# An LSTM and a spiking layer in one kernel: i and g in one activation, one wait ahead of h, f turned into PSUM, and another order of the first loads

## Chip, cores and metric

One Trainium2 chip (trn2), one NeuronCore. The metric is the device time of one execution in microseconds (us). The engines are named as the profile names them: PE is TensorE (PEld its weight loads), DVE VectorE, ACT ScalarE, POOL GpSimd, SP SyncE.

## What is computed

Two recurrent layers over 1024 time steps, for 2 sequences of 256 features each, in fp32. `x` is [2, 1024, 256]; the first layer is an LSTM, the second a layer of spiking units.

```
a = x_t @ Wx + b + h @ Wh                     # 4 gates of 256
i, f, o = sigmoid(...); g = tanh(...)
c = f * c + i * g;  h = o * tanh(c)           # h0 = cond, c0 = 0
y_t = x_t + h
u = a_ * (u - s) + (1 - a_) * (y_t @ W.T + s @ Vz);  s = (u > 1)
out_t = y_t + s
```

Neither layer can be done for several steps at once: h of a step needs h of the step before, and s needs s of the step before. The spiking layer can lag behind the LSTM.

## The kernel before

**Layout.** The 256 units lie as 4 groups of 64; a group sits on 32 partitions, in 2 halves, so that one tile of 128 partitions by 2 halves by 2 sequences (`KB` = 4 numbers a partition) holds a state. The four gates are formed in four PSUM banks. For f and i the product has the batch on the partitions (`product`, L199: 8 matmuls, each two passes, so 16 in the trace), and DVE turns the result with a 32x32 transposition (L321 for f into `ft` in SBUF, L323 for i into `it_ps` in the bank `unit_ps`). For g and o the product has the units on the partitions already (`product_unit`, L209: 16 matmuls, 32 in the trace) and needs no turn.

**Sigmoid by tanh.** h and c are kept doubled, so sigmoid(a) becomes (1 + tanh(a/2)) / 2 with a scale of 0.25 in the activation; g needs a scale of 0.5. In a step ACT makes five activations, in this order: tf from `ft` (L403), i from `it_ps` (L406), g from `g_ps` (L409), o (L412), and tanh of c (L415). DVE makes (1 + tf) * c/2 into `scan_add` (L329), then one `tensor_tensor_scan` (L333) that combines it with i and g to the new c, then h = (1 + to) * tanh(c) (L350), then c/2 for the next step (L356).

**Order of the work.** Every engine has its own instruction list, written out by hand, and semaphores between them. The steps go in chunks of 4 (`STEPS`). PE does in a step: f, i, g, o from h; then the product of the spiking layer (`pe_rec`, `rec_ps`); then a share of the next chunk's input products (`pe_next`: `gi_ps`, `yfo_ps`) or, in step 0 of a chunk, the input product of the spiking layer (`pe_y`). Step 3 has one idle matmul (L247) in front of `rec_ps`. DVE does in a step, behind h: c/2, then `dve_spike` (rec turned L301, u L311, spikes L314), then the turns of f and i of the next step. Between scan and h, steps 1, 2 and 3 each have one more turn (wy, g_next, o_next, all L301). The spiking layer lags 5 steps (`LAG`) behind. At the end of a chunk ACT copies the sums of input product and bias into the four banks (L418 to L425), and PE waits for each of these copies in step 0 (`f_set`, `i_set`, `g_set`, `o_set`). In step 3 h is written twice, once for the next step and once, into slot 4, for the output (L350, L353).

**Semaphores.** A chunk loop keeps its values in registers; a `REGISTER_ALU` makes the value for a wait. Of two waits in front of one instruction, the trace shows one on the instruction and the other as an instruction of its own. h waits for `o_ready` and `tanh_ready`; the second stands by itself, as L348.

```
            dve.wait_ge(o_ready, t + 1)
            dve.wait_ge(tanh_ready, t + 1)
```

**Loops.** PE and POOL loop over single chunks, ACT over 8, DVE over 12.

**Start.** SP loads x, wx and wh, then, when both matrices have landed, alpha, v, noteye, eye and wt. ACT's queue loads five small tensors (cond, alpha, and the bias in three forms). PE does 14 idle matmuls (L640), then the first seeds (`pe_first_seeds`), which add the bias by a matmul with `bias_row`, doubled by ACT (L595).

## Time and profile before

| | |
|---|---|
| median of 3 runs | 2105.0 us (2104.1 to 2105.99) |
| the profiled execution | 2107.55 us |
| its span (first to last instruction) | 2105.0 us |
| PE busy | 1880.0 us, 89% |
| DVE busy | 1668.1 us, 79% |
| ACT busy | 1037.0 us, 49% |
| POOL busy | 958.2 us, 46% |
| granted TensorE clock, mean | 0.991 |
| DMA | 8.80 MB, mean 4 GB/s |

The span is 1024 steps in a row, each of about 2 us, behind a start of some 20 us. Busy shares say little about such a kernel: what counts is the chain from one h to the next, which passes over PE, DVE and ACT. The way to read it is the timeline of one chunk in the middle, engine by engine, where a row gives start and duration in us, and what the engine waited for in brackets.

### The profile page before, as it was taken

The page shows a single profiled execution, that of the slowest core. Times are in us where ns is not written, and L with a number is a line of the kernel's source. Part 1 is how long each engine was busy: PE and PEld are TensorE (multiplying, and loading weights), DVE is VectorE, ACT ScalarE, POOL GpSimd, SP SyncE. Part 2 cuts the span into 40 slices and gives each one's busy share as a digit, 9 for nine tenths or more (in the row PEclk, how much of TensorE's full clock was granted, in tenths as well). Part 3 has the DMA queues.
Part 4 walks back from the last instruction along what each step waited for, and adds up shares of the span by engine and source line. Part 5 has one row for each costly group of instructions (what it writes and reads, how often), then busy time and mean ns, then how long its engine had stood idle before and what let it go on. Part 6 is the DMA issues. An engine that isn't in the chain of part 4 may idle for free. (4 is left out here: it accounts for less than half of the span.)

```text
span 2105.0 us, 311959 instructions
## 1 busy us (share of the span) xinstructions
PE 1880.0 (89%) x135610; PEld 1640.4 (78%) x135610; DVE 1668.1 (79%) x10258; ACT 1037.0 (49%) x6659; POOL 958.2 (46%) x4368
## 2 busy tenths in 40 slices
PE   6998898989898998989898989989898989899987
PEld 5777777777777777777777777778777777777776
DVE  2888788888888888888888888888888878788887
ACT  2555454545454544545454545454454545454554
POOL 2444444444444444444444444444444444444444
PEclk7999999999999999999999999999999999999999
DMA  2000000000000000000000000000000000000000
GB/s 67 3 3 2 3 2 3 2 3 2 3 3 3 3 3 3 3 3 3 3 2 3 2 3 2 3 3 3 2 3 3 3 3 3 3 2 3 2 3 3
DMA packets 75597, 8.80 MB, mean 4 GB/s; under 512 B 74433, under 2 KB 74689, under 8 KB 75202
## 3 DMA queue, kind: packets, MB, share of 16 engines
q1 hardware_dynamic: 74880, 7.51, 2.6%
q14 instruction: 130, 1.06, 0.2%
q8 instruction: 9, 0.15, 0.0%
q10 hardware_dynamic: 578, 0.08, 0.0%
HBM read 5.46 MB, written 2.10 MB: 4 GB/s over the span
## 5 line engine op out<-in xcount | busy, mean ns | idle before, releaser
L199 PE MATMUL f_ps<-wh_sb,h_pad 128*8 128x64 f32 x16384 | 421.8, 220 | 147.3 <-DVE h_pad L350 133.8
L403 ACT ACTIVATE tf<-ft 128x4 f32<-128x4 f32 x1024 | 210.7, 206 | 608.5 <-DVE ft L321 608.5
L209 PE MATMUL o_ps<-h_pad,wh_sb 128*32 128x2 f32 x32768 | 484.3, 174 | 7.4 <-issue 7.4
L199 PE MATMUL rec_ps<-v_sb,spikes 128*2 128x64 f32 x16400 | 463.2, 219 | 5.2 <-DVE spikes L314 4.0
L209 PE MATMUL g_ps<-h_pad,wh_sb 128*32 128x2 f32 x32768 | 466.3, 172 | 1.0 <-issue 1.0
L199 PEld LDWEIGHTS f_ps<-wh_sb,h_pad 128*8 128x8 f32 x16384 | 245.0, 89 | 262.0 <-DVE h_pad L350 241.0
L209 PEld LDWEIGHTS g_ps<-h_pad,wh_sb 128*32 128x32 f32 x32768 | 432.0, 111 | 1.0 <-issue 1.0
L199 PE MATMUL i_ps<-wh_sb,h_pad 128*8 128x64 f32 x16384 | 418.9, 220 | 0.0
L209 PEld LDWEIGHTS o_ps<-h_pad,wh_sb 128*32 128x32 f32 x32768 | 398.4, 108 | 7.8 <-issue 7.8
L431 POOL TENSOR_TENSOR decay<-u,a_unit 128x4 f32<-128x4 f32 x1024 | 204.1, 199 | 206.2 <-DVE u L311 206.1
L350 DVE SCALAR_TENSOR_TENSOR h_pad<-to,unit_ps 128x4 f32<-128x4 f32 x1024 | 162.2, 158 | 159.6 <-ACT unit_ps L415 120.0
L199 PEld LDWEIGHTS i_ps<-wh_sb,h_pad 128*8 128x8 f32 x16384 | 286.2, 90 | 0.0
L241 PE MATMUL gi_ps<-wx_sb,x_seed 128*8 128x64 f32 x8192 | 258.8, 220 | 24.9
L321 DVE STREAM_TRANSPOSE ft<-f_ps 128x64 f32<-128x64 f32 x1024 | 255.9, 250 | 29.0 <-PE f_ps L199 15.0
L199 PEld LDWEIGHTS rec_ps<-v_sb,spikes 128*2 128x2 f32 x16400 | 257.0, 83 | 27.7 <-DVE spikes L314 5.0
L437 POOL TENSOR_TENSOR drive<-decay,wy 128x4 f32<-128x4 f32 x1024 | 206.8, 202 | 142.4 <-DVE wy L301 82.2
L323 DVE STREAM_TRANSPOSE unit_ps<-i_ps 128x64 f32<-128x64 f32 x1024 | 260.5, 254 | 1.2 <-PE i_ps L199 1.1
L333 DVE TENSOR_TENSOR_SCAN unit_ps<-scan_mul,scan_add 128x12 f32<-128x12 f32 x1024 | 197.5, 193 | 76.3 <-ACT scan_mul L409 3.0
L301 DVE STREAM_TRANSPOSE rec<-rec_ps 128x64 f32<-128x64 f32 x1024 | 248.4, 243 | 7.9 <-PE rec_ps L199 4.3
L241 PE MATMUL yfo_ps<-wx_sb,x_seed 128*8 128x64 f32 x8192 | 210.5, 220 | 27.6 <-DVE wy L301 9.5
L329 DVE SCALAR_TENSOR_TENSOR scan_add<-tf,c_half 128x4 f32<-128x4 f32 x1024 | 169.6, 166 | 74.8 <-ACT tf L403 0.2
L412 ACT ACTIVATE to<-o_ps 128x4 f32<-128x4 f32 x1024 | 177.7, 174 | 52.7 <-PE o_ps L209 9.9
(83 smaller groups left out, 2730.7 us busy)
## 6 DMA issues: line engine op xcount, KB each, us to landing
x_load<-x SPq DMA_DIRECT2D x257, 8.0 KB, 1.6
out<-out_unit SPq DMA_DIRECT2D x256, 8.0 KB, 1.4
wx_sb<-wx SPq DMA_DIRECT2D x1, 1024.0 KB, 5.4
wh_sb<-wh SPq DMA_DIRECT2D x1, 1024.0 KB, 7.8
v_sb<-v SPq DMA_DIRECT2D x1, 256.0 KB, 4.1
noteye_sb<-noteye SPq DMA_DIRECT2D x1, 256.0 KB, 4.3
eye_sb<-eye SPq DMA_DIRECT2D x1, 256.0 KB, 4.5
wt_sb<-wt SPq DMA_DIRECT2D x1, 256.0 KB, 5.7
```

Source lines behind the costliest of these rows:

```text
L199: last = nc.tensor.matmul(ps[C * j:C * j + rows, 0:HB], left(k), w[:, k, lo:lo + HB], start=start and k == 0, stop=k == HALVES - 1, skip_g ...
L209: last = nc.tensor.matmul(ps[C * j:C * (j + 1), m, cols], w[:, k, lo:lo + C], right(k), start=False, stop=k == HALVES - 1, skip_group_chec ...
L241: last = nc.tensor.matmul(ps[C * j:C * j + ROWS, 0:HB], x_seed[:, k, :], cols, start=k == 0, stop=k == HALVES - 1, skip_group_check=True)
L301: return nc.vector.transpose(unit.rearrange("p k r -> p (k r)"), ps[:, 0:HALVES * C])
L321: nc.vector.transpose(ft[:, :], f_ps[:, 0:HB]).then_inc(ft_ready, 1)
L323: nc.vector.transpose(it_ps, i_ps[:, 0:HB]).then_inc(it_ready, 1)
L329: nc.vector.scalar_tensor_tensor(out=scan_add[:, :, 2], in0=tf[:, :], scalar=1.0, in1=c_half[:, :], op0=ALU.add, op1=ALU.mult).then_inc(sc ...
L333: nc.vector.tensor_tensor_scan(scan_flat, scan_mul[:, :, :].rearrange("p m s -> p (m s)"), scan_add[:, :, :].rearrange("p m s -> p (m s)") ...
L403: nc.scalar.activation(by_half(tf[:, :]), batch_rows(ft[:, :]), ACT.Tanh, scale=0.25).then_inc(forget_parts, 1)
L412: nc.scalar.activation(by_half(to[:, :]), o_ps[:, :, lo:hi], ACT.Tanh, scale=0.25).then_inc(o_ready, 1)
L431: nc.gpsimd.tensor_tensor(decay[:, :], u[:, :], a_unit[:, :], ALU.mult).then_inc(decay_ready, 1)
L437: nc.gpsimd.tensor_tensor(by_half(drive[:, :]), by_half(decay[:, :]), wy[:, :, BATCH * slot:BATCH * (slot + 1)], ALU.add).then_inc(u_parts, 1)
```

## The change

- g's weights (in `wx_sb` and `wh_sb`) are doubled by ACT at the start, and its bias is taken four times, so g needs the same scale of 0.25 as i. The banks of i's turn and of g become one tensor of two banks, `pair_ps`, and one activation reads 2 x 4 numbers from both banks and writes both inputs of the scan, which now lie in one tile, `scan_in`. It waits for one semaphore, `ig_parts`, that DVE's turn of i and PE's g product raise.
- h waits for one semaphore, `h_parts`, which both o's and c's activations raise. It is written once a step, into slot s + 1; step 0 reads slot 4 (`last_h`), and POOL's y waits for `h_ready`.
- f is turned into PSUM, in the bank of `rec_ps`. So PE waits for `forget_parts` (tf is read) in front of what it writes into that bank.
- The waits of the three turns between scan and h stand in front of (1 + tf) * c/2.
- Start: the small tensors come in one load; alpha's row comes on ACT's queue; eye, v, noteye, wt are loaded once wx has landed, behind x of chunk 1; 25 idle matmuls in place of 14; the first seeds have no bias matmul, DVE adds the bias to the banks; POOL's preparation of v is split around its other early work.

```diff
-WARM_UPS, WARM_SEEDS, WARM_COLS = 14, 4, 512
+WARM_UPS, WARM_SEEDS, WARM_COLS = 25, 4, 512
...
-        scan_mul = sb("scan_mul", [128, KB, 3])
-        scan_add = sb("scan_add", [128, KB, 3])
+
+        scan_in = sb("scan_in", [128, 2, HALVES + 1, BATCH, 3])
+        scan_line = scan_in[:, :, :, :, :].rearrange("p n k b s -> p (n k b s)")
+        add_line, mul_line = (scan_line[:, lo:lo + 3 * KB] for lo in (1, 3 * (KB + BATCH)))
+        scan_add, scan_mul = (a.rearrange("p (m s) -> p m s", s=3) for a in (add_line, mul_line))
+        ig_tanh = scan_in[:, :, 0:HALVES, :, 2]
 
...
-        f_ps, i_ps, o_bank, g_bank = bank("f_ps"), bank("i_ps"), bank("o_ps"), bank("g_ps")
-        unit_ps = bank("unit_ps")
+        f_ps, i_ps, o_bank = bank("f_ps"), bank("i_ps"), bank("o_ps")
+
+        pair_ps = ctx.enter_context(nc.psum_tensor("pair_ps", [128, 2, 512], F32))
+        unit_ps, g_bank = pair_ps[:, 0], pair_ps[:, 1]
         it_ps, c_tanh = unit_ps[:, 0:HB], unit_ps[:, 2 * HB:2 * HB + KB]
+        ig_ps = pair_ps[:, :, 0:HB].rearrange("p n (k r) -> p n k r", r=C)
         scan_flat = unit_ps[:, HB:HB + 3 * KB]
         scan = scan_flat.rearrange("p (m s) -> p m s", s=3)
-        g_ps, o_ps = (b[:, 0:HALVES * ROWS].rearrange("p (k r) -> p k r", r=ROWS) for b in (g_bank, o_bank))
+        g_ps, o_ps = (b[:, 0:HALVES * C].rearrange("p (k r) -> p k r", r=C)[:, :, 0:ROWS] for b in (g_bank, o_bank))
+
         rec_ps = bank("rec_ps")
+        ft_ps = rec_ps[:, HB:2 * HB]
...
+        def last_h(s):
+
+            return s if s else STEPS
...
-            for ps, gate in ((f_ps, F), (i_ps, I)):
-                for j in range(GROUPS):
-                    nc.tensor.matmul(ps[C * j:C * j + ROWS, 0:HB], ones[:, :],
-                                     bias_row[:, gate + HB * j:gate + HB * (j + 1)],
-                                     start=True, stop=False, skip_group_check=True)
-                product(ps, ROWS, lambda k: x_seed[:, k, :], wx_sb, False, gate)
-            for ps, gate in ((g_ps, G), (o_ps, O)):
-                for m in range(HALVES):
-                    for j in range(GROUPS):
-                        lo = gate + 128 * m + C * j
-                        nc.tensor.matmul(ps[C * j:C * (j + 1), m, :], bias_row[:, lo:lo + C], ones[:, :],
-                                         start=m == 0, stop=False, skip_group_check=True)
-                last = product_unit(ps, lambda k: x_seed[:, k, :], wx_sb, gate, slice(0, ROWS))
-            last.then_inc(first_seeded, 1)
+            product(f_ps, ROWS, lambda k: x_seed[:, k, :], wx_sb, True, F).then_inc(first_seeded, 1)
+            product(i_ps, ROWS, lambda k: x_seed[:, k, :], wx_sb, True, I).then_inc(first_seeded, 1)
+            product_unit(o_ps, lambda k: x_seed[:, k, :], wx_sb, O, slice(0, ROWS), True).then_inc(first_seeded, 1)
+            pe.wait_ge(g_doubled, 1)
+            product_unit(g_ps, lambda k: x_seed[:, k, :], wx_sb, G, slice(0, ROWS), True).then_inc(first_seeded, 1)
...
-        def pe_rec(pe, s, vv, zeros=0):
+        def pe_rec(pe, s, vv, zeros=0, lstm=True):
 
             pe.wait_ge(s_ready, vv + 1 + EARLY)
+            if lstm:
+
+                pe.wait_ge(forget_parts, 2 * (vv + LAG + 1))
             pe_zeros(zeros)
             product(rec_ps, BATCH, lambda k: spikes[:, k, (s - 2) % STEPS, :], v_sb, True).then_inc(rec_summed, 1)
 
         def pe_lstm(pe, t0, s, first=False):
 
-            t, at = t0 + s, BATCH * s
-            new = s == 0 and not first
+            t, at, slot = t0 + s, BATCH * s, last_h(s)
+
+            def gate_set(signal, n):
+
+                if first and s == 0:
+                    pe.wait_ge(first_set, n)
+                elif s == 0:
+                    pe.wait_ge(signal, t0)
+
             pe.wait_ge(h_ready, t + 1)
-            if new:
-                pe.wait_ge(f_set, t0)
-            product(f_ps, ROWS, lambda k: h_left(s, k, at), wh_sb, False, F).then_inc(f_summed, 1)
-            if new:
-                pe.wait_ge(i_set, t0)
-            product(i_ps, ROWS, lambda k: h_left(s, k, at), wh_sb, False, I).then_inc(i_summed, 1)
-            if new:
-                pe.wait_ge(g_set, t0)
-            product_unit(g_ps, lambda k: h_of(s)[:, k, :], wh_sb, G, slice(at, at + BATCH)).then_inc(g_summed, 1)
-            if new:
-                pe.wait_ge(o_set, t0)
-            product_unit(o_ps, lambda k: h_of(s)[:, k, :], wh_sb, O, slice(at, at + BATCH)).then_inc(o_summed, 1)
+            gate_set(f_set, 1)
+            product(f_ps, ROWS, lambda k: h_left(slot, k, at), wh_sb, False, F).then_inc(f_summed, 1)
+            gate_set(i_set, 2)
+            product(i_ps, ROWS, lambda k: h_left(slot, k, at), wh_sb, False, I).then_inc(i_summed, 1)
+            if first and s == 0:
+                pe.wait_ge(g_doubled, 2)
+            gate_set(g_set, 4)
+            product_unit(g_ps, lambda k: h_of(slot)[:, k, :], wh_sb, G, slice(at, at + BATCH)).then_inc(ig_parts, 1)
+            gate_set(o_set, 3)
+            product_unit(o_ps, lambda k: h_of(slot)[:, k, :], wh_sb, O, slice(at, at + BATCH)).then_inc(o_summed, 1)
...
             dve.wait_ge(f_summed, t + 1)
-            nc.vector.transpose(ft[:, :], f_ps[:, 0:HB]).then_inc(ft_ready, 1)
+            nc.vector.transpose(ft_ps, f_ps[:, 0:HB]).then_inc(ft_ready, 1)
             dve.wait_ge(i_summed, t + 1)
-            nc.vector.transpose(it_ps, i_ps[:, 0:HB]).then_inc(it_ready, 1)
+            nc.vector.transpose(it_ps, i_ps[:, 0:HB]).then_inc(ig_parts, 1)
             if spiking and s == 0:
 
                 dve.wait_ge(y_ready, t)
+
+            if spiking and s == 1:
+                dve.wait_ge(wy_summed, t0)
+            if s == 2:
+                dve.wait_ge(g_multiplied, t0 + STEPS)
+                dve.wait_ge(g_set, t0)
+            if s == 3:
+                dve.wait_ge(o_multiplied, t0 + STEPS)
+                dve.wait_ge(o_set, t0)
 
             dve.wait_ge(forget_parts, 2 * (t + 1))
             nc.vector.scalar_tensor_tensor(out=scan_add[:, :, 2], in0=tf[:, :], scalar=1.0, in1=c_half[:, :],
                                            op0=ALU.add, op1=ALU.mult).then_inc(scan_parts, 1)
 
-            dve.wait_ge(scan_parts, 3 * (t + 1))
-            nc.vector.tensor_tensor_scan(scan_flat, scan_mul[:, :, :].rearrange("p m s -> p (m s)"),
-                                         scan_add[:, :, :].rearrange("p m s -> p (m s)"),
+            dve.wait_ge(scan_parts, 2 * (t + 1))
+            nc.vector.tensor_tensor_scan(scan_flat, mul_line, add_line,
                                          0.0, ALU.mult, ALU.add).then_inc(c_ready, 1)
 
             if spiking and s == 1:
-                dve_wy(dve, t0)
+                turn_wy()
             if s == 2:
-                dve.wait_ge(g_multiplied, t0 + STEPS)
-                dve.wait_ge(g_set, t0)
                 turn(g_next[:, :, :], gi_ps).then_inc(g_turned, STEPS)
             if s == 3:
-                dve.wait_ge(o_multiplied, t0 + STEPS)
-                dve.wait_ge(o_set, t0)
                 turn(o_next[:, :, :], yfo_ps).then_inc(o_turned, STEPS)
-            dve.wait_ge(o_ready, t + 1)
-            dve.wait_ge(tanh_ready, t + 1)
-
-            nc.vector.scalar_tensor_tensor(out=h_of((s + 1) % STEPS), in0=gate_o, scalar=1.0,
-                                           in1=by_half(c_tanh), op0=ALU.add, op1=ALU.mult).then_inc(h_ready, 1)
-            if s == STEPS - 1:
-                nc.vector.scalar_tensor_tensor(out=h_of(STEPS), in0=gate_o, scalar=1.0,
-                                               in1=by_half(c_tanh), op0=ALU.add,
-                                               op1=ALU.mult).then_inc(h_kept, STEPS)
+
+            dve.wait_ge(h_parts, 2 * (t + 1))
+            nc.vector.scalar_tensor_tensor(out=h_of(s + 1), in0=gate_o, scalar=1.0, in1=by_half(c_tanh),
+                                           op0=ALU.add, op1=ALU.mult).then_inc(h_ready, 1)
             nc.vector.tensor_scalar(c_half[:, :], scan[:, :, 2], 0.5, None, ALU.mult).then_inc(forget_parts, 1)
...
                 act.wait_ge(ft_ready, t + 1)
-                nc.scalar.activation(by_half(tf[:, :]), batch_rows(ft[:, :]),
+                nc.scalar.activation(by_half(tf[:, :]), batch_rows(ft_ps),
                                      ACT.Tanh, scale=0.25).then_inc(forget_parts, 1)
-                act.wait_ge(it_ready, t + 1)
-                nc.scalar.activation(by_half(scan_add[:, :, 1]), batch_rows(it_ps),
-                                     ACT.Tanh, scale=0.25).then_inc(scan_parts, 1)
-                act.wait_ge(g_summed, t + 1)
-                nc.scalar.activation(by_half(scan_mul[:, :, 2]), g_ps[:, :, lo:hi],
-                                     ACT.Tanh, scale=0.5).then_inc(scan_parts, 1)
+
+                act.wait_ge(ig_parts, 2 * (t + 1))
+                nc.scalar.activation(ig_tanh, ig_ps[:, :, :, lo:hi], ACT.Tanh, scale=0.25).then_inc(scan_parts, 1)
                 act.wait_ge(o_summed, t + 1)
                 nc.scalar.activation(by_half(to[:, :]), o_ps[:, :, lo:hi],
-                                     ACT.Tanh, scale=0.25).then_inc(o_ready, 1)
+                                     ACT.Tanh, scale=0.25).then_inc(h_parts, 1)
                 act.wait_ge(c_ready, t + 1)
-                nc.scalar.activation(c_tanh, scan[:, :, 2], ACT.Tanh, scale=0.5).then_inc(tanh_ready, 1)
+                nc.scalar.activation(c_tanh, scan[:, :, 2], ACT.Tanh, scale=0.5).then_inc(h_parts, 1)
...
-            act.wait_ge(o_ready, t0 + STEPS)
+            act.wait_ge(h_parts, 2 * (t0 + STEPS) - 1)
...
-            pool.wait_ge(h_kept, t0)
+            pool.wait_ge(h_ready, t0 + 1)
...
             load_matrix(wh_sb, wh, wh_in)
-
-            sp.wait_ge(first_in, 16)
-            sp.wait_ge(wh_in, 16)
-            sp.dma_start(a_row[:, :], alpha_row.to_broadcast([128, HID])).then_inc(weights_in, 16)
-            for dst, src in ((v_sb, v), (noteye_sb, noteye), (eye_sb, eye), (wt_sb, wt)):
-                load_matrix(dst, src, weights_in)
             sp.wait_ge(x_doubled, STEPS)
             load_x(1)
+
+            sp.wait_ge(first_in, 16)
+            load_matrix(eye_sb, eye, eye_in)
+            for dst, src in ((v_sb, v), (noteye_sb, noteye)):
+                load_matrix(dst, src, v_in)
+            load_matrix(wt_sb, wt, wt_in)
...
-            act.dma_start(cond_sb[:, :], cond).then_inc(cond_in, 16)
-            act.dma_start(a_raw[:, :], alpha_unit).then_inc(cond_in, 16)
-            act.dma_start(bias_row[:, :], bias).then_inc(bias_in, 16)
-            act.dma_start(bias_fi[:, :, :].rearrange("p n c -> p (n c)"), bias_lines).then_inc(bias_in, 16)
-            act.dma_start(bias_go[:, :, :].rearrange("p n k -> p (n k)"), bias_units).then_inc(bias_in, 16)
+            act.dma_start(small_sb[:, :], small).then_inc(small_in, 16)
+            act.dma_start(a_row[:, :], alpha_row.to_broadcast([128, HID])).then_inc(alpha_in, 16)
...
-            act.wait_ge(bias_in, 16 * 3)
-            nc.scalar.activation(bias_row[:, :], bias_row[:, :], ACT.Copy, scale=2.0).then_inc(bias_doubled, 1)
+
+            for signal, w in ((first_in, wx_sb), (wh_in, wh_sb)):
+                act.wait_ge(signal, 16)
+                nc.scalar.activation(w[:, :, G:G + HID], w[:, :, G:G + HID], ACT.Copy, scale=2.0).then_inc(g_doubled, 1)
...
+            for n, (ps, gate) in enumerate(((f_ps, 0), (i_ps, 1))):
+                dve.wait_ge(first_seeded, n + 1)
+                nc.vector.scalar_tensor_tensor(out=ps[:, 0:HB], in0=raw_fi[:, gate, :], scalar=2.0, in1=ps[:, 0:HB],
+                                               op0=ALU.mult, op1=ALU.add).then_inc(first_set, 1)
+            for n, (ps, gate, times) in enumerate(((o_ps, 1, 2.0), (g_ps, 0, 4.0))):
+                dve.wait_ge(first_seeded, n + 3)
+                nc.vector.scalar_tensor_tensor(
+                    out=ps, in0=raw_go[:, gate, :].unsqueeze(2).to_broadcast([128, HALVES, ROWS]), scalar=times,
+                    in1=ps, op0=ALU.mult, op1=ALU.add).then_inc(first_set, 1)
...
                 pe_lstm(pe, 0, s, True)
+                pe.wait_ge(forget_parts, 2 * (s + 1))
                 pe_zeros((3, 2, 1, 3)[s])
```

The places where the instruction lists differ, as built. First DVE, in its loop, one step that has the turn of wy between scan and h. `ft` and `unit_ps` are the turned f and i before; in the list of the change they lie in `rec_ps` and `pair_ps`. Before:

```order
L320 REGISTER_ALU
L321 STREAM_TRANSPOSE ft<-f_ps 128x64 [waits f_summed]
L323 STREAM_TRANSPOSE unit_ps<-i_ps 128x64 [waits i_summed]
L328 REGISTER_ALU
L329 SCALAR_TENSOR_TENSOR scan_add<-tf,c_half 128x4 [waits forget_parts]
L332 REGISTER_ALU
L333 SCALAR_TENSOR_TENSOR unit_ps<-scan_mul,scan_add 128x12 [waits scan_parts]
L301 STREAM_TRANSPOSE wy<-yfo_ps 128x64 [waits wy_summed]
L350 SCALAR_TENSOR_TENSOR h_pad<-to,unit_ps 128x2x2 [waits tanh_ready,o_ready]
L356 TENSOR_SCALAR c_half<-unit_ps 128x4
```

With the change:

```order
L336 REGISTER_ALU
L337 STREAM_TRANSPOSE rec_ps<-f_ps 128x64 [waits f_summed]
L339 STREAM_TRANSPOSE pair_ps<-i_ps 128x64 [waits i_summed]
L353 REGISTER_ALU [waits wy_summed]
L354 SCALAR_TENSOR_TENSOR scan_in<-tf,c_half 128x4 [waits forget_parts]
L358 SCALAR_TENSOR_TENSOR pair_ps<-scan_in 128x12 [waits scan_parts]
L318 STREAM_TRANSPOSE wy<-yfo_ps 128x64
L369 SCALAR_TENSOR_TENSOR h_pad<-to,pair_ps 128x2x2 [waits h_parts]
L371 TENSOR_SCALAR c_half<-pair_ps 128x4
```

h has one wait in place of two, the wait for wy has moved onto the register instruction ahead of the tf product, and the register instruction ahead of the scan is gone.

Second PE, in its loop, the end of a step's gates and what follows (a step without the idle matmul). Before:

```order
L209 MATMUL g_ps<-h_pad,wh_sb 32x2 x16
L209 MATMUL o_ps<-h_pad,wh_sb 32x2 x16
L276 REGISTER_ALU
L199 MATMUL rec_ps<-v_sb,spikes 2x64 [waits s_ready]
L199 MATMUL rec_ps<-v_sb,spikes 2x64 x7
```

With the change:

```order
L226 MATMUL pair_ps<-h_pad,wh_sb 32x2 x16
L226 MATMUL o_ps<-h_pad,wh_sb 32x2 x16
L285 REGISTER_ALU
L288 REGISTER_ALU [waits s_ready]
L216 MATMUL rec_ps<-v_sb,spikes 2x64 [waits forget_parts]
L216 MATMUL rec_ps<-v_sb,spikes 2x64 x7
```

One register instruction more stands ahead of the product, and the product waits for tf as well as for the spikes.

## Rows read from the trace of the kernel before

**Rows 1.** Timeline of DVE, one chunk: start us, duration us, instruction.

```profile
1001.19 0.16 DVE L350 SCALAR_TENSOR_TENSOR h_pad<-to,unit_ps 128x4 f32<-128x4 f32 x1 [0.29 <-ACT unit_ps L415]
...
1002.11 0.27 DVE L323 STREAM_TRANSPOSE unit_ps<-i_ps 128x64 f32<-128x64 f32 x1
1002.44 0.16 DVE L329 SCALAR_TENSOR_TENSOR scan_add<-tf,c_half 128x4 f32<-128x4 f32 x1
1002.68 0.19 DVE L333 TENSOR_TENSOR_SCAN unit_ps<-scan_mul,scan_add 128x12 f32<-128x12 f32 x1
1002.78 0.23 DVE L301 STREAM_TRANSPOSE wy<-yfo_ps 128x64 f32<-128x64 f32 x1
1003.17 0.16 DVE L350 SCALAR_TENSOR_TENSOR h_pad<-to,unit_ps 128x4 f32<-128x4 f32 x1 [0.15 <-ACT unit_ps L415]
...
1004.65 0.19 DVE L333 TENSOR_TENSOR_SCAN unit_ps<-scan_mul,scan_add 128x12 f32<-128x12 f32 x1
1004.86 0.25 DVE L301 STREAM_TRANSPOSE g_next<-gi_ps 128x64 f32<-128x64 f32 x1
1005.14 0.16 DVE L350 SCALAR_TENSOR_TENSOR h_pad<-to,unit_ps 128x4 f32<-128x4 f32 x1
...
1007.14 0.16 DVE L350 SCALAR_TENSOR_TENSOR h_pad<-to,unit_ps 128x4 f32<-128x4 f32 x1
1007.22 0.15 DVE L353 SCALAR_TENSOR_TENSOR h_pad<-to,unit_ps 128x4 f32<-128x4 f32 x1
...
1008.45 0.17 DVE L329 SCALAR_TENSOR_TENSOR scan_add<-tf,c_half 128x4 f32<-128x4 f32 x1
1008.65 0.20 DVE L333 TENSOR_TENSOR_SCAN unit_ps<-scan_mul,scan_add 128x12 f32<-128x12 f32 x1
1009.14 0.16 DVE L350 SCALAR_TENSOR_TENSOR h_pad<-to,unit_ps 128x4 f32<-128x4 f32 x1 [0.29 <-ACT unit_ps L415]
```

**Rows 2.** Timeline of ACT, the same chunk.

```profile
1002.20 0.21 ACT L403 ACTIVATE tf<-ft 128x4 f32<-128x4 f32 x1 [1.11 <-DVE ft L321]
1002.41 0.17 ACT L406 ACTIVATE scan_add<-unit_ps 128x4 f32<-128x4 f32 x1
1002.48 0.17 ACT L409 ACTIVATE scan_mul<-g_ps 128x4 f32<-128x4 f32 x1
...
1002.91 0.16 ACT L415 ACTIVATE unit_ps<-unit_ps 128x4 f32<-128x4 f32 x1
...
1006.95 0.23 ACT L418 ACTIVATE f_ps<-f_next 128x64 f32<-128x64 f32 x1
```

**Rows 3.** Timeline of PE, the same chunk.

```profile
1001.63 0.41 PE L199 MATMUL i_ps<-wh_sb,h_pad 128*8 128x64 f32 x16
...
1005.16 0.41 PE L241 MATMUL gi_ps<-wx_sb,x_seed 128*8 128x64 f32 x16
1005.39 0.41 PE L199 MATMUL f_ps<-wh_sb,h_pad 128*8 128x64 f32 x16
...
1007.36 0.41 PE L199 MATMUL f_ps<-wh_sb,h_pad 128*8 128x64 f32 x16 [0.34 <-DVE h_pad L350]
```

**Rows 4.** Groups of ACT's instructions by form, 60 us to 2095: busy us, mean ns.

```profile
L403 ACT ACTIVATE tf<-ft 128x4 f32<-128x4 f32 x1011 | 208.1, 206 | 591.7 <-DVE ft L321 591.7
L406 ACT ACTIVATE scan_add<-unit_ps 128x4 f32<-128x4 f32 x1011 | 177.6, 176 | 9.1
```

**Rows 5.** The waits that stand by themselves at line 348: ns min/median/max, first, last.

```profile
L348 DVEq EVENT_SEMAPHORE  x1024: 21/21/21, 19.5 to 2094.6; - x171
```

**Rows 6.** Timeline of all engines at the start.

```profile
9.53 0.33 SPq L520 DMA_DIRECT2D a_row<-alpha_row  x1
...
11.08 0.40 PE L218 MATMUL f_ps<-bias_row,ones 1*8 1x64 f32 x8 [5.32 <-ACT bias_row L595]
...
15.28 0.40 PE L199 MATMUL f_ps<-wh_sb,h_pad 128*8 128x64 f32 x6
...
22.77 0.28 PE L209 MATMUL o_ps<-h_pad,wh_sb 128*32 128x2 f32 x13 [1.94 <-issue]
```

98 lines of the change are left out of this document (50 added, 48 removed).

## The prediction

> **What bounds the kernel now.** The shares of busy time in the table say PE 89% and DVE 79%, but neither is the bound: each waits in every step. Line 348 stands once ahead of each h, so the mean step is (2094.6 - 19.5) / 1023 = 2.03 us [rows 5]. I read the timeline of one chunk in the middle, first DVE [rows 1], then what ACT and PE did at the moments when DVE waited [rows 2, 3]. The four steps from h at 1001.19 to h at 1009.14 take 1.98, 1.97, 2.00 and 2.00, 7.95 in all [rows 1]. (The mean is higher because the first steps and some at loop branches are longer; I leave those as they are.)
>
> In such a step the chain is this. h starts at 1001.19; PE has the i product from 1001.63, and its end is 1002.04 [rows 3]. DVE turns i from 1002.11 to 1002.38 [rows 1]; ACT takes i at 1002.41 and g at 1002.48, which ends at 1002.65 [rows 2]. The scan runs from 1002.68 to 1002.87 [rows 1], tanh of c from 1002.91 to 1003.07 [rows 2], and h starts at 1003.17 [rows 1]. Beside it runs f: tf is ready at 1002.41 [rows 2], and (1 + tf) * c/2 ends at 1002.60 [rows 1], 0.08 before the scan. So the turn of i, two activations, scan, tanh and h set the step; the reader should see that every link follows the one before it by 0.03 to 0.04, except two: g, which starts 0.07 behind i, and h, which starts 0.10 behind the end of tanh.
>
> **h's wait.** The 0.10 is an ordinary hand-over of 0.03 (as from g to the scan) and 0.07 for the wait of line 348, which stands as an instruction of its own in all 1024 steps and starts only when tanh is done [rows 5]. With one semaphore for o and c the wait sits on h itself. Gain 0.07 in each step, 0.28 a chunk. In three steps a turn stands between scan and h; its waits go ahead of the tf product, where DVE has 0.06 of idle time behind the turn of i. A turn starts 0.10 behind the scan (wy, 1002.78) and takes 0.25 at most, the new h comes 0.42 behind the scan's start (0.19 + 0.04 + 0.16 + 0.03): it is no obstacle.
>
> **One activation for i and g.** g's start 0.07 behind i goes. The new activation has 8 numbers a partition in place of 4, over two banks. No row has that form. The nearest rows are 4 numbers from PSUM at 0.176 [rows 4] and 64 into PSUM at 0.23 (f_ps) [rows 2]; 8 lie close to the first, I take 0.18. At the far end stands the time that the two spend together, 1002.41 to 1002.65, 0.24 [rows 2]. So it ends 0.18 behind 1002.41, at 1002.59, where g ended at 1002.65: gain 0.06. The Trainium skill (ScalarE: Activation LUTs, Rules for kernel authors) prices an activation's elements at about 0.83 ns each; that is an estimate of 3 ns for four more, and the gain by it would be the same 0.06.
>
> This gain counts only if the other branch into the scan keeps up. (1 + tf) * c/2 ends at 1002.60 and hands over in 0.03, so it would hold the scan at 1002.63 and only 0.05 would be gained.
>
> **f turned into PSUM.** ACT takes 0.206 for tf from SBUF, and 0.176 for i from PSUM, in the same form [rows 4]; tf will take 0.18, and this branch is ready 0.03 earlier, at 1002.57. It then doesn't hold the scan. Bounds: 0 and 0.03. DVE's turn takes 0.23 to 0.25 into SBUF (wy, g_next) and 0.27 into PSUM (i) [rows 1], so it costs between 0 and 0.04 here, and its own overlap with the turn of i can hide it. What speaks against it in the Trainium skill is VectorE: DVE Perf Modes, Specifications: VectorE sits closer to SBUF, ScalarE closer to PSUM. The rule makes DVE's part dearer and ACT's cheaper, and the rows agree on both sides; by the whole 0.04 this branch would be ready at 1002.61, 0.02 behind the new activation, and the sum 20 us worse. I leave the term at nothing, since the turn of i starts only when its product is done (1002.11, 0.07 behind it), so its 0.27 may hold some waiting; the other case is a rival below.
>
> **PE's new waits.** The register instruction and the wait for tf stand in front of the `rec_ps` product, and behind them the input products of PE's queue. tf ends at about 1002.38, and `rec_ps` started later than that before. Its result is wanted a step later, behind c/2. I cost it at nothing; its cover is PE's idle time in front of the next f product. In the third step there is no such cover now: the `gi_ps` product starts at 1005.16, and f at 1005.39, 0.25 behind h, where it is 0.22 otherwise (1007.36 less 1007.14) [rows 1, 3]. The turn of g_next starts 0.21 behind the scan (1004.65, 1004.86), where wy's starts 0.10 behind (1002.68, 1002.78) [rows 1]. With its waits moved ahead it gains this 0.11 beside the 0.06 of the scan, 0.17 against h's 0.13, so `gi_ps` is out of the way and the 0.03 goes. Gain 0.03 a chunk.
>
> **h written once.** The second write takes DVE 0.07 a chunk (1007.22, then c/2) [rows 1]. In the step behind it the scan starts 1.51 behind h (1008.65), and 0.03 behind the end of the tf product (1008.62): here f's branch is what holds it. With the write gone, this step is like the others up to the scan: 1.51 becomes 1.49, and with the merged activation 1.43. I count 0.06 for the merge as in the others and 0.02 for the write.
>
> **The chunk's first step gives some back.** The copy of f's bank starts at 1006.95 and ends at 1007.18 [rows 2], 0.04 behind h's start; PE needs it before f at 1007.36 [rows 3]. h will come 0.07 earlier against ACT's queue, so the copy ends 0.11 behind it, and with the 0.18 that lay between copy and f at most, f starts 0.29 behind h, 0.07 late. PE's loop branch is done by 1007.36 at the latest, so it bounds the delay at 0.13, what h gains. Bounds: 0 and 0.13. Since h, not the copy, released f there (its row names h), I take 0.03.
>
> **The sum.** A chunk: 0.28 + 4 x 0.06 + 0.03 + 0.02 - 0.03 = 0.54. From the first fast steps on there are about 254 chunks: 137 us. Then the start. The first seeds wait until 11.08 for the bias row from ACT, and the first f product of h starts at 15.28 [rows 6]. Both big matrices have landed at 9.53, when SP goes on [rows 6]. Without bias row and bias products the seeds start at about 8, when 25 idle products are through, and f at about 11: gain 4; ends 0 and 5.8 (15.28 less 9.53). Preparing v earlier on POOL hides behind PE's first steps, and so does doubling g's weights. Sum: 2105.0 of span less 137 less 4 is 1964. The profiled execution took 2107.55 for this span, 2.5 above the median of 2105.0; the median after is then the same 1964, by 2105.0 less 141.
>
> **Rivals.**
> - *f's branch holds the scan.* If tf from PSUM still takes 0.206, or the turn takes 0.04 more, the scan gains less by 0.02 a step: 1964 + 20 = 1984. For it: only 0.02 lie between the two branches, and the turn of i, into PSUM, takes 0.27 [rows 1]. Against it: four numbers from PSUM take 0.176 [rows 4].
> - *PE comes late at the chunk's head.* The loop branch and the wait for f's copy have no cover when h comes earlier; f of the first step is 0.13 late in place of 0.03: 254 x 0.10 = 25, so 1989. For it: DVE's h came 0.22 before f there, and nothing shows how long PE had been ready. Against it: f's row names h as what released it [rows 3].
> - *Merging gives nothing.* The activation over two banks takes the 0.24 that the two took. Then 254 x 0.24 = 61 come back: 2025.
> - *The change doesn't do what it says for h.* If the 0.10 is the way from ACT's write to DVE and not line 348, it stays: 254 x 0.28 = 71, so 2035. Against it: 0.03 from ACT to the scan, 1024 waits at line 348 that each start behind tanh [rows 5].
> - *Slower: PE's loop no longer fits what PE holds of its instructions.* The loop's body has a few register instructions more. In the first pass of its code PE stands still for 1.94 us in front of the o products with no wait that the profile shows [rows 6]; one such pause in each pass would cost 1.94 a chunk against 0.54 gained: 1964 + 254 x 1.94 = 2457. It decides from 0.54 a chunk on. Against it: the body grows by a few in over 500.
>
> **Chances and numbers.** Forecast 0.58; f's branch 0.13; PE at the head 0.12; no gain by merging 0.06; h's wait stays 0.06; slower 0.05. The predicted time is the forecast's 1964. The range has to hold the first three cases (0.83): below, an activation of 0.17 in place of 0.18 (-10), the start's 5.8 (-2) and no loss at the head (-8) together give 1944, and one will hardly have all, so 1948; above, 1989 and some of f's branch: 1998. A change of 0.2% (4 us) is about what a measurement of this kernel can tell from none. Faster 0.93, same 0.02, slower 0.05.
>
> **What would show it.** In the profile after, three steps of a chunk take 1.84 to 1.85, the one behind a chunk's last h 1.88; no wait by itself stands between tanh and h, and h starts 0.03 behind tanh's end; one activation of about 0.18 starts 0.03 behind the turn of i; tf takes 0.18; f starts 0.22 behind h in the third step also. The forecast is wrong if the scan follows the tf product and not the activation, if the f product of a chunk's first step starts more than 0.25 behind h, or if PE has pauses that no wait explains.

## The result, and the profile after

The changed kernel takes 1973.94 us (median of 4 runs, 1972.66 to 1976.04) where the kernel before takes 2105.09 beside it: a ratio of 0.9378, 95% interval 0.9362 to 0.9394. The forecast was 1964. The profiled execution took 1973.86 for a span of 1972.1.

First the timeline of DVE in one chunk after (start us, duration us, engine, line, instruction). It answers to [rows 1].

```profile
1003.13 0.16 DVE L369 SCALAR_TENSOR_TENSOR h_pad<-to,pair_ps 128x4 f32<-128x4 f32 x1 [0.22 <-ACT pair_ps L428]
...
1004.05 0.27 DVE L339 STREAM_TRANSPOSE pair_ps<-i_ps 128x64 f32<-128x64 f32 x1
1004.36 0.17 DVE L354 SCALAR_TENSOR_TENSOR scan_in<-tf,c_half 128x4 f32<-128x4 f32 x1
1004.56 0.19 DVE L358 TENSOR_TENSOR_SCAN pair_ps<-scan_in 128x12 f32<-128x12 f32 x1
1004.66 0.23 DVE L318 STREAM_TRANSPOSE wy<-yfo_ps 128x64 f32<-128x64 f32 x1
1004.98 0.16 DVE L369 SCALAR_TENSOR_TENSOR h_pad<-to,pair_ps 128x4 f32<-128x4 f32 x1
...
1006.41 0.23 DVE L358 TENSOR_TENSOR_SCAN pair_ps<-scan_in 128x12 f32<-128x12 f32 x1
1006.55 0.22 DVE L318 STREAM_TRANSPOSE g_next<-gi_ps 128x64 f32<-128x64 f32 x1
1006.86 0.16 DVE L369 SCALAR_TENSOR_TENSOR h_pad<-to,pair_ps 128x4 f32<-128x4 f32 x1
...
1008.29 0.23 DVE L358 TENSOR_TENSOR_SCAN pair_ps<-scan_in 128x12 f32<-128x12 f32 x1
...
1008.74 0.16 DVE L369 SCALAR_TENSOR_TENSOR h_pad<-to,pair_ps 128x4 f32<-128x4 f32 x1
...
1010.20 0.19 DVE L358 TENSOR_TENSOR_SCAN pair_ps<-scan_in 128x12 f32<-128x12 f32 x1
1010.61 0.16 DVE L369 SCALAR_TENSOR_TENSOR h_pad<-to,pair_ps 128x4 f32<-128x4 f32 x1 [0.23 <-ACT pair_ps L428]
```

The timeline of ACT in the same chunk, against [rows 2]:

```profile
1004.15 0.17 ACT L419 ACTIVATE tf<-rec_ps 128x4 f32<-128x4 f32 x1 [1.05 <-DVE rec_ps L337]
1004.35 0.18 ACT L423 ACTIVATE scan_in<-pair_ps 128x8 f32<-128x8 f32 x1
...
1004.79 0.16 ACT L428 ACTIVATE pair_ps<-pair_ps 128x4 f32<-128x4 f32 x1
...
1008.62 0.23 ACT L431 ACTIVATE f_ps<-f_next 128x64 f32<-128x64 f32 x1
```

And PE, against [rows 3]:

```profile
1006.83 0.41 PE L250 MATMUL gi_ps<-wx_sb,x_seed 128*8 128x64 f32 x16
1007.07 0.41 PE L216 MATMUL f_ps<-wh_sb,h_pad 128*8 128x64 f32 x16
...
1008.99 0.41 PE L216 MATMUL f_ps<-wh_sb,h_pad 128*8 128x64 f32 x16 [0.25 <-DVE h_pad L369]
```

The steps take 1.85, 1.88, 1.88 and 1.87. No wait stands between tanh and h, and h starts 0.03 behind tanh's end (1004.79 + 0.16, 1004.98). One activation of 0.18 takes i and g. In the third step f starts 0.21 behind h (1006.86, 1007.07), in the chunk's first 0.25 (1008.74, 1008.99). All of this was forecast, but for the steps themselves: three were to take 1.84 to 1.85, and only one does. In the two that take 1.88 there is one thing that the forecast did not have: **the scan takes 0.23 in the two steps with the turns of g_next and o_next**, and 0.19 in the others.

POOL, which the forecast left out of the chain, shows why. The timeline of POOL in the same two steps:

```profile
1006.39 0.20 POOL L450 TENSOR_TENSOR drive<-decay,wy 128x4 f32<-128x4 f32 x1
...
1008.28 0.20 POOL L450 TENSOR_TENSOR drive<-decay,wy 128x4 f32<-128x4 f32 x1
```

Each long scan starts 0.01 to 0.02 behind a `drive`, and ends 0.04 behind its end (medians over the run: 0.012 and 0.037). The groups of DVE's and ACT's instructions by form, 60 us to the end (busy us, mean ns), answer to [rows 4]:

```profile
L358 DVE TENSOR_TENSOR_SCAN pair_ps<-scan_in 128x12 f32<-128x12 f32 x1007 | 210.0, 209 | 49.3
L423 ACT ACTIVATE scan_in<-pair_ps 128x8 f32<-128x8 f32 x1006 | 182.1, 181 | 38.0 <-DVE pair_ps L339 4.7
L419 ACT ACTIVATE tf<-rec_ps 128x4 f32<-128x4 f32 x1006 | 174.2, 173 | 521.7 <-DVE rec_ps L337 521.7
L337 DVE STREAM_TRANSPOSE rec_ps<-f_ps 128x64 f32<-128x64 f32 x1006 | 265.4, 264 | 12.4 <-issue 12.4
```

The mean scan is 209 ns. In the kernel before, 60 us to 2095, the same group has 192:

```profile
L333 DVE TENSOR_TENSOR_SCAN unit_ps<-scan_mul,scan_add 128x12 f32<-128x12 f32 x1011 | 194.4, 192 | 72.9
```

For all that follows I took the starts of all h of each profile and, for each of a chunk's four steps, the median over the run in ns. What a run has beyond its medians I call its **pauses**. Each ratio is to runs of the kernel before that were made beside it.

| kernel | four steps | chunk | pauses from step 16 on | ratio to before (95%) |
|---|---|---|---|---|
| before | 1973, 1974, 2003, 2000 | 7950 | 26 us | 1 |
| after | 1845, 1881, 1880, 1872 | 7478 | 20 us | 0.9378 (0.9362-0.9394) |
| h waits twice | 1916, 1922, 1913, 1958 | 7709 | 44 us | 0.9743 (0.9729-0.9758) |
| two activations | 1904, 1905, 1904, 1953 | 7666 | 18 us | 0.9576 (0.9562-0.9591) |
| f in SBUF | 1862, 1883, 1883, 1871 | 7499 | 21 us | 0.9394 (0.9380-0.9409) |
| h written twice | 1844, 1880, 1880, 1953 | 7557 | 13 us | 0.9440 (0.9427-0.9453) |
| turns wait late | 1844, 1880, 1909, 1871 | 7504 | 21 us | 0.9418 (0.9404-0.9433) |
| before, h on one semaphore | 1905, 1904, 2005, 1969 | 7783 | 23 us | 0.9776 (0.9761-0.9791) |
| decay and drive first | 1846, 1888, 1887, 1871 | 7492 | 20 us | 0.9381 (0.9368-0.9394) |
| decay first | 1847, 1846, 1845, 1875 | 7413 | 21 us | 0.9302 (0.9289-0.9315) |
| f's copy early | 1846, 1880, 1880, 1846 | 7452 | 21 us | 0.9350 (0.9337-0.9363) |
| both of these | 1845, 1846, 1842, 1846 | 7379 | 22 us | 0.9276 (0.9263-0.9288) |
| both, and an idle write | 1845, 1845, 1845, 1846 | 7381 | 16 us | 0.9233 (0.9220-0.9245) |
| decay first, f in SBUF | 1860, 1860, 1847, 1872 | 7439 | 21 us | 0.9347 (0.9334-0.9360) |

From before to after: 252 chunks by 0.472 are 119 us, the pauses 6. The first h starts at 13.5 in place of 19.5, 6.0 earlier, and the first 16 steps give 2.6 more; the end takes 0.6 back. In all 133, the difference of the spans.

### The profile page after: what moved, and what is told of

The parts are those of the page before. It is cut to its first block and busy times, and to the rows that moved or that the text cites. A ratio compares the mean times of both kernels' runs of the same rounds, so it can differ in the third digit from the quotient of the medians.

```text
span 1972.1 us, 310622 instructions
## 1 busy us (share of the span) xinstructions
PE 1879.1 (95%) x135573; PEld 1689.5 (86%) x135573; DVE 1645.8 (83%) x10006; ACT 950.7 (48%) x5636; POOL 952.2 (48%) x4368
## 5 line engine op out<-in xcount | busy, mean ns | idle before, releaser
L226 PE MATMUL pair_ps<-h_pad,wh_sb 128*32 128x2 f32 x32768 | 465.6, 172 | 0.0
L419 ACT ACTIVATE tf<-rec_ps 128x4 f32<-128x4 f32 x1024 | 177.3, 173 | 538.5 <-DVE rec_ps L337 538.5
L226 PEld LDWEIGHTS pair_ps<-h_pad,wh_sb 128*32 128x32 f32 x32768 | 431.3, 111 | 0.2 <-ACT wh_sb L610 0.2
L216 PEld LDWEIGHTS rec_ps<-v_sb,spikes 128*2 128x2 f32 x16400 | 248.6, 83 | 81.5 <-ACT tf L419 12.3
L337 DVE STREAM_TRANSPOSE rec_ps<-f_ps 128x64 f32<-128x64 f32 x1024 | 270.2, 264 | 25.4 <-issue 13.1
L339 DVE STREAM_TRANSPOSE pair_ps<-i_ps 128x64 f32<-128x64 f32 x1024 | 270.9, 265 | 3.6 <-PE i_ps L216 0.8
L369 DVE SCALAR_TENSOR_TENSOR h_pad<-to,pair_ps 128x4 f32<-128x4 f32 x1024 | 163.2, 159 | 122.6 <-ACT pair_ps L428 57.9
L358 DVE TENSOR_TENSOR_SCAN pair_ps<-scan_in 128x12 f32<-128x12 f32 x1024 | 214.2, 209 | 50.8 <-ACT scan_in L423 1.0
L423 ACT ACTIVATE scan_in<-pair_ps 128x8 f32<-128x8 f32 x1024 | 185.4, 181 | 40.4 <-DVE pair_ps L339 5.0
```

Of the source, the lines that this page charges most:

```text
L216: last = nc.tensor.matmul(ps[C * j:C * j + rows, 0:HB], left(k), w[:, k, lo:lo + HB], start=start and k == 0, stop=k == HALVES - 1, skip_g ...
L226: last = nc.tensor.matmul(ps[C * j:C * (j + 1), m, cols], w[:, k, lo:lo + C], right(k), start=start and m == 0 and k == 0, stop=k == HALVE ...
L337: nc.vector.transpose(ft_ps, f_ps[:, 0:HB]).then_inc(ft_ready, 1)
L339: nc.vector.transpose(it_ps, i_ps[:, 0:HB]).then_inc(ig_parts, 1)
L358: nc.vector.tensor_tensor_scan(scan_flat, mul_line, add_line, 0.0, ALU.mult, ALU.add).then_inc(c_ready, 1)
L419: nc.scalar.activation(by_half(tf[:, :]), batch_rows(ft_ps), ACT.Tanh, scale=0.25).then_inc(forget_parts, 1)
```

## Experiments

My theory was: h's own wait cost 0.07 a step, the second activation 0.06, f's copy at a chunk's head 0.03 a chunk, and POOL's `drive` lengthens two scans by 0.035 each, which is what the forecast lacked. The rival for the last was that the turn behind the scan, or PE's writes, did it. Differences in us between kernels are differences of the ratios times 2105.

**1. h on two semaphores.**

```diff
-            dve.wait_ge(h_parts, 2 * (t + 1))
+            dve.wait_ge(o_ready, t + 1)
+            dve.wait_ge(tanh_ready, t + 1)
```

> The change, but h waits again for o and for c on two semaphores, so that one wait stands as an instruction of its own ahead of h. Theory (h's own wait cost 0.07 us in each step): h starts 0.10 behind the end of tanh again, all else alike, and the time is 1974 + 254 x 4 x 0.06 to 0.07 = 2035 to 2045. Rival (the 0.07 was the way from ACT to DVE, or is hidden behind another link now): h stays 0.03 behind tanh, or the time moves by under 20 us. A second thing to see: with h 0.07 later the POOL work meets the scan at another phase, so the scan of the two steps in which it takes 0.227 may change too.

77 us slower, above the range of 61 to 71. The wait is back as an instruction of its own; line 370, its waits (ns min/median/max, first, last):

```profile
L370 DVEq EVENT_SEMAPHORE  x1024: 21/21/21, 13.2 to 2043.0; - x171
```

The first step grows by 0.071. The second and third grow by 0.041 and 0.033, since their scans are back at 0.19: `drive` now starts 0.08 before the scan. That is the theory's 0.07 less the 0.035. In the fourth two other POOL instructions meet the tf product and the scan (0.197 and 0.203), so 0.086. This makes 58 us. The pauses are 24 more: DVE stands still at five places in 48 steps in place of three. Together that is 82, where the spans differ by 81 and the ratios by 77. So the size was off because code that is one instruction longer in each step pauses elsewhere and more often.

**2. Two activations behind the one wait.**

```diff
-                nc.scalar.activation(ig_tanh, ig_ps[:, :, :, lo:hi], ...).then_inc(scan_parts, 1)
+                nc.scalar.activation(ig_tanh[:, 0], ig_ps[:, 0, :, lo:hi], ...)
+                nc.scalar.activation(ig_tanh[:, 1], ig_ps[:, 1, :, lo:hi], ...).then_inc(scan_parts, 1)
```

> The change, but i and g go through two activations, both behind the one wait for both parts. Theory (merging gained one activation's share): two activations of 0.176 issued back to back end 0.06 to 0.07 later than the one of 0.18, so 254 x 4 x 0.06 to 0.07 = 61 to 71 us slower, 2035 to 2045. If the lengthened scans (0.227 in two steps of a chunk) come from the moment at which POOL's drive starts against the scan, the scan comes 0.06 later and they go back to 0.19, which gives 254 x 2 x 0.035 = 18 back: 2017 to 2027. Rival (merging gave nothing, the gain came from elsewhere): under 15 us.

42 us slower (0.0198), 1 under the 43 to 53 that the theory had for its case with `drive`. The steps grow by 0.059, 0.024, 0.024 and 0.081. The scan starts 0.06 later in each and takes 0.192 in the first three, `drive` being 0.07 ahead of it: 0.059 less 0.035 is 0.024. In the fourth it meets POOL's `decay` (0.026 behind its start) and takes 0.213. By the first three steps merging is worth 0.06, and the cost of POOL moves with the phase.

**3. decay and drive ahead of the bias sums.**

```diff
-            if more:
-                pool_rows_bias(pool, f_next, 0, f_taken, f_next_ready, t0)
             pool_decay(pool, t0 - STEPS + 1)
             pool_drive(pool, 1, t0 - STEPS + 1)
             if more:
+                pool_rows_bias(pool, f_next, 0, f_taken, f_next_ready, t0)
```

The same was done for slot 2 and `i_next`.

> The change, but in the steps of slots 1 and 2 POOL computes decay and drive ahead of the bias sums of f_next and i_next, so that drive is over, or nearly so, when the scan starts. Theory (the scan takes 0.227 in place of 0.192 in two steps of a chunk because POOL's two-input operation starts within 0.02 of it): the scan takes 0.19 in all four steps, 254 x 2 x 0.035 = 18 us less, 1956, if the later bias sums do not make a copy at the chunk's head late. Rival (the scan is longer because of the turn behind it, or of what PE writes): 0.227 stays and the time is within 3 us of 1974.

Nothing gained (0.9381), and neither theory as written: the scan is at 0.19 in all steps, but the tf product took what it gave. Timeline of DVE, then of POOL, in the step of the turn of g_next:

```profile
1009.56 0.21 DVE L354 SCALAR_TENSOR_TENSOR scan_in<-tf,c_half 128x4 f32<-128x4 f32 x1
1009.80 0.19 DVE L358 TENSOR_TENSOR_SCAN pair_ps<-scan_in 128x12 f32<-128x12 f32 x1
```

```profile
1009.27 0.20 POOL L450 TENSOR_TENSOR drive<-decay,wy 128x4 f32<-128x4 f32 x1
1009.43 0.32 POOL L471 TENSOR_TENSOR f_next<-f_next,bias_fi 128x64 f32<-128x64 f32 x1
```

The bias sum now runs from 1009.43 to 1009.75 and the tf product ends at 1009.77, 0.02 behind it (medians: 0.209 in this step, 0.240 in the next, where 0.166 is usual). The turn and PE had not changed, so the rival fell; a POOL instruction beside either DVE instruction does it.

**4. decay first, drive behind the bias sum.**

```diff
+            pool_decay(pool, t0 - STEPS + 1)
             if more:
                 pool_rows_bias(pool, f_next, 0, f_taken, f_next_ready, t0)
-            pool_decay(pool, t0 - STEPS + 1)
             pool_drive(pool, 1, t0 - STEPS + 1)
```

The same was done for slot 2.

> The change, but POOL computes decay of slots 1 and 2 ahead of the bias sums of f_next and i_next, and drive behind them. The run in which both decay and drive went ahead gave nothing: the scan was back at 0.192 in all steps, but the tf product of the two steps took 0.209 and 0.240 in place of 0.166, since the bias sum then ran beside it. Theory (a two-input operation of DVE whose operands are in SBUF ends no earlier than 0.02 to 0.04 behind a POOL operation that started up to 0.05 before it): now drive runs from about 1.14 to 1.34 behind h, the tf product from 1.23 to 1.39, the scan from 1.43 to 1.62, so that neither is held. Scan 0.192 and tf product 0.166 in all four steps, 254 x 2 x 0.035 = 18 us less than the change: ratio 0.929 to 0.930 where the change has 0.938. Rival (any POOL work beside DVE costs it the same, wherever it lies): the tf product gets longer by 0.03 to 0.04 and the time is within 4 us of the change.

16 us faster than the change, by the ratios and by the medians (0.065 a chunk); 13.5 by the spans, as among other things the first h comes 0.95 later. DVE, then POOL, in that step:

```profile
1000.26 0.17 DVE L354 SCALAR_TENSOR_TENSOR scan_in<-tf,c_half 128x4 f32<-128x4 f32 x1
1000.46 0.19 DVE L358 TENSOR_TENSOR_SCAN pair_ps<-scan_in 128x12 f32<-128x12 f32 x1
```

```profile
999.89 0.32 POOL L471 TENSOR_TENSOR f_next<-f_next,bias_fi 128x64 f32<-128x64 f32 x1
1000.17 0.20 POOL L450 TENSOR_TENSOR drive<-decay,wy 128x4 f32<-128x4 f32 x1
```

`drive` ends at 1000.37, before the scan starts, and before the tf product ends by itself. The second and third steps fall to 1846 and 1845, the forecast's 1.84 to 1.85. Only the order of POOL's instructions differs from the change, so the cause is shown.

**5. f's copy early**, ahead of o's activation in the chunk's last step, and both edits together.

```diff
+                if s == STEPS - 1:
+                    act.wait_ge(f_next_ready, t0 + STEPS)
+                    nc.scalar.activation(f_ps[:, 0:HB], f_next[:, :], ACT.Copy).then_inc(f_set, STEPS)
                 act.wait_ge(o_summed, t + 1)
```

The lines behind the loop go.

> The change, but ACT's copy of f_next into f's bank comes ahead of o's activation in the chunk's last step instead of behind tanh of c. Theory (the copy, 0.11 to 0.12 behind h, is what makes f of a chunk's first step start 0.25 behind h in place of 0.216): f starts at 0.216, the step behind a chunk's last h takes 1.845 in place of 1.872, 254 x 0.03 = 7 to 8 us less than the change: ratio 0.934. It costs if the copy holds up o's activation and so h: the activation has 0.2 of room beside the scan, the copy takes 0.23, so h could come 0.02 to 0.04 later once a chunk, which would cancel the gain. Rival (PE's loop branch is what delays f there, not the copy): 1.872 stays, within 2 us of the change.

> Both of the two edits before, decay first and f's copy early. Theory: the two are in different steps and add up, 18 + 7 = 25 us less than the change, ratio 0.926. If the earlier copy cancels itself by holding o's activation, as decay first alone, 0.929 to 0.930.

6 us faster alone (the intervals of the ratios overlap a little), and 21 together, where 16 + 6 were had apart and the theory had 25. The step behind the last h falls from 1872 to 1846. The timeline of PE at the chunk's head, where h starts at 1005.96:

```profile
1006.17 0.35 PE L216 MATMUL f_ps<-wh_sb,h_pad 128*8 128x64 f32 x11 [0.20 <-DVE h_pad L369]
```

f starts 0.21 behind h in place of 0.25. So the copy was what delayed it, and not PE's loop branch.

**6. The kernel before, h on one semaphore.** Only the waits of h are changed, as in the change.

> The kernel before with one edit: one semaphore for o and c in place of two, so that h waits by itself. Theory (the wait as an instruction of its own costs 0.07 in each step): 254 x 0.28 = 71 us less than before, ratio 0.966, with h 0.03 behind the end of tanh. h's second write and f's copy at the chunk's head stay as they are, so a few us of it may go to the copy (0.03 a chunk, 8 us): 0.966 to 0.970. If the earlier h brings POOL's drive against the scan here also, up to 18 us less of gain: 0.975. Rival (the wait alone gives little, it is hidden until the activations are merged): above 0.99.

47 us faster, less than the 63 to 71 of the theory, and under the 53 that its case with POOL allowed. Two steps gain 0.068 and 0.070, the fourth 0.031, the third nothing. The timeline of DVE and then of PE at the third step:

```profile
1053.95 0.25 DVE L300 STREAM_TRANSPOSE g_next<-gi_ps 128x64 f32<-128x64 f32 x1
1054.16 0.16 DVE L348 SCALAR_TENSOR_TENSOR h_pad<-to,unit_ps 128x4 f32<-128x4 f32 x1
```

```profile
1054.25 0.41 PE L240 MATMUL gi_ps<-wx_sb,x_seed 128*8 128x64 f32 x16
1054.48 0.41 PE L198 MATMUL f_ps<-wh_sb,h_pad 128*8 128x64 f32 x16
```

h comes earlier, but the turn of g_next does not, and PE's product behind that turn stands in front of f, which starts 0.32 behind h. In the fourth f starts 0.25 behind h, as f's copy is late there, and POOL lengthens the tf product and the scan (0.193, 0.203).

**7. The turns' waits behind the scan again.**

```diff
-            if s == 2:
-                dve.wait_ge(g_multiplied, t0 + STEPS)
-                dve.wait_ge(g_set, t0)
...
             if s == 2:
+                dve.wait_ge(g_multiplied, t0 + STEPS)
+                dve.wait_ge(g_set, t0)
                 turn(g_next[:, :, :], gi_ps).then_inc(g_turned, STEPS)
```

> The change, but the waits of the turns of g_next and o_next stand behind the scan again, as before. In the kernel before with h on one semaphore, three steps took 1.90, 1.90 and 1.97, but the third still 2.005, because the product of i_next's bank stood in front of f there (f started 0.317 behind h in place of 0.213). Theory: the same comes back here. The turn of g_next starts 0.10 later, so does that product, h does not move, and f of the third step starts 0.30 to 0.35 behind h: 0.10 to 0.13 a chunk, 25 to 33 us more than the change, ratio 0.950 to 0.954. Rival (the waits' place gives nothing, the third step is held by another cause): within 5 us of the change.

8 us slower, not 25 to 33. f of the third step does start late, 0.28 behind h, 0.07 more than in the change; but this moves the scan of that step 0.06 later, out of the way of `drive` (which now starts 0.01 behind the scan, and itself takes 0.230 in place of 0.202), so that the scan takes 0.192. The step grows by 0.029.

**8. decay first, and f turned into SBUF; before it, f in SBUF alone.**

```diff
-        ft_ps = rec_ps[:, HB:2 * HB]
+        ft_ps = sb("ft", [128, HB])[:, :]
```

PE's waits for tf are gone too.

> The change, but f is turned into SBUF again (and PE's waits for tf, which only the shared bank needs, are gone). Theory: the turn takes 0.25 again, tf 0.206; tf's branch is then 0.02 nearer to the scan, and as the scan now starts 0.03 to 0.04 behind the end of the merged activation with the tf product done at about the same time, 0.02 of 0.03 are lost in each step: 10 to 25 us slower, 1984 to 1999. Rival (f's branch has room enough, the PSUM turn gave nothing): within 5 us of 1974. Third possibility: PE's wait for tf in front of the recurrent product was costing something, then it is faster than 1974.

> Decay first as in the run before, and f turned into SBUF again. With POOL out of the scan's way the 0.03 of tf can be seen without it. Theory (in the run with f in SBUF alone, the step behind a chunk's first h took 1.862 in place of 1.845, and the next two were covered by the scan that POOL held): 0.017 in two steps (the third has f earlier, and in the chunk's first step the turn of i is late anyway), 254 x 0.034 = 9 us more than decay first alone, ratio 0.934. Rival (the PSUM turn is worth nothing): within 3 us of decay first, 0.930.

Alone 3 us slower by the ratios, whose intervals overlap, and 5 by the medians (0.021 a chunk): under the theory's 10 to 25, and about the rival's 5. One step grows by 0.017, the next two by 0.002 and 0.003. On top of decay first it is 9 us by the ratios and 5 by the spans, and now two steps grow, by 0.013 and 0.014. So the turn into PSUM is worth something in two steps of a chunk, and in the change POOL's hold on the scan hid it in one of them (there the scan takes 0.210 with f in SBUF, and 0.227 in the change).

**9. A chunk's last h written twice.** The second write stands behind the first again, in the step of the turn of o_next.

> The change, but a chunk's last h is written twice again. Theory: the second write pushes c/2 and the spike work back by 0.07 behind that h, and the turn of f with them; the turn of i, which starts 0.944 behind h there, has little room, so the scan of that step starts 0.02 to 0.05 later: 5 to 13 us more than the change, ratio 0.940 to 0.944. Rival (the 0.07 is hidden, since f comes late in that step anyway): within 3 us.

13 us slower, and that agreement in size was luck. The step behind grows by 0.081, 20 us, as the tf product starts 0.07 later and then meets POOL's doubling of x (0.198) and the scan meets `decay` (0.202). Against it, 7 us of pauses are gone: DVE has one instruction more in a chunk, and two of its three pauses in 48 steps are no longer there.

**10. An idle write of DVE**, on top of the two edits of 5.

```diff
+            if spiking and s == 0:
+                nc.vector.memset(spare[:, :], 0.0)
+
             dve.wait_ge(h_parts, 2 * (t + 1))
```

> The version with decay first and f's copy early, and one idle write of DVE more in a chunk (four zeros into a spare tile, beside tanh of c in a step that has no other DVE work there). In that version DVE stands still three times in 48 steps with no wait that the profile shows: 0.20 us ahead of a turn of i, 0.16 ahead of a tf product and 0.68 at its loop's branch, 21 us in all. In the run with h written twice, which has one DVE instruction more in a chunk, only the one at the branch was left. Theory: the pauses belong to fixed places in DVE's code, and with 12 instructions more in 48 steps they fall elsewhere; where they fall beside waiting they cost nothing: between 0 and 7 us less than without the idle write, and the medians of the four steps stay at 1.845. Rival (the pauses go with time or with another engine): 0.20 and 0.16 stay at the same steps, and the time is the same within 2 us.

9 us faster (7 by the spans, the theory's upper end), with the four medians unchanged. In the version without it, the timeline of DVE, then of ACT, at one of the pauses:

```profile
1009.57 0.27 DVE L337 STREAM_TRANSPOSE rec_ps<-f_ps 128x64 f32<-128x64 f32 x1
1009.97 0.27 DVE L339 STREAM_TRANSPOSE pair_ps<-i_ps 128x64 f32<-128x64 f32 x1
```

```profile
1009.87 0.17 ACT L419 ACTIVATE tf<-rec_ps 128x4 f32<-128x4 f32 x1 [0.30 <-DVE rec_ps L337]
1010.26 0.18 ACT L423 ACTIVATE scan_in<-pair_ps 128x8 f32<-128x8 f32 x1 [0.22 <-DVE pair_ps L339]
```

The turn of i starts 0.40 behind that of f, elsewhere 0.19, and the bracket that would name a releaser is missing: DVE is behind, and nobody made it wait. With the idle write, 0.20 and 0.16 are gone from these places and only the 0.68 at the loop's branch is left. The pauses belong to places in DVE's code. What DVE does in them no run shows. This version, 1944 us, is the fastest of all.

## Why the prediction was right or wrong

The direction, the range and the forecast of most links held; the forecast was 10 us too fast, since it left POOL out of the chain, in the loop and at the start.

- **h's wait, 0.28 a chunk.** Right: 0.071 where nothing else moves with it (experiment 1, first step; 0.068 and 0.070 in experiment 6). That it could be had in all four steps rests on the other parts of the change: alone it gives 0.167.
- **One activation, 4 x 0.06.** Right: 0.059 in three steps. It takes 0.181, taken at 0.18. By the Trainium skill (ScalarE: Activation LUTs, Rules for kernel authors) four more numbers are an estimate of 3 ns; the rows give 181 against 176, 5 ns.
- **f turned into PSUM, nothing.** The turn went from 0.250 to 0.265, tf from 0.206 to 0.173, and the Trainium skill's rule (VectorE: DVE Perf Modes, Specifications) holds on both sides. The branch doesn't hold the scan: it follows the activation by 0.03. Without the PSUM turn 0.027 a chunk is lost once POOL is out of the way (experiment 8, second run), less than the 0.04 (4 x 0.01) that the forecast gave for it, and 0.021 in the change as it stands.
- **Third step, 0.03.** f starts at 0.21, as forecast. Experiment 7 gives 0.03 for the step, but as 0.064 less 0.035 of POOL.
- **h written once, 0.02.** Putting the write back costs 0.081 (experiment 9), of which 0.04 are POOL's holds on the tf product and the scan, and 0.04 the write. The step as a whole was forecast at 1.88 and takes 1.872.
- **The chunk's head, -0.03.** Right: f at 0.25 behind h, and experiment 5 gives it back (0.026).
- **The step that failed is the sum.** It took every duration from the trace of before, and let DVE's scan move against POOL's work, without asking what POOL runs beside it. Two scans of a chunk grew from 0.192 to 0.227: 254 x 0.07 = 18 us. The gain of a chunk was forecast at 0.54 and measured at 0.47. Nothing in the list of rivals had it. Yet the trace of before shows the hold, at full length, in the second step of its start, where POOL prepares v. The timeline of DVE, then of POOL, in the kernel before:

```profile
20.77 0.39 DVE L329 SCALAR_TENSOR_TENSOR scan_add<-tf,c_half 128x4 f32<-128x4 f32 x1
21.19 0.67 DVE L333 TENSOR_TENSOR_SCAN unit_ps<-scan_mul,scan_add 128x12 f32<-128x12 f32 x1
```

```profile
20.41 1.41 POOL L564 TENSOR_TENSOR eye_sb<-eye_sb,a_row 128x256 f32<-128x256 f32 x2
```

The scan takes 0.67 in place of 0.19 and ends at 21.86, 0.04 behind the second of POOL's two instructions; the tf product takes 0.39 in place of 0.17.

- **The start, 4.** The timeline of PE at the start of the changed kernel, against [rows 6]:

```profile
11.12 0.41 PE L216 MATMUL f_ps<-wh_sb,h_pad 128*8 128x64 f32 x16 [0.17 <-DMA wh_sb<-wh]
...
13.92 0.39 PE L256 MATMUL rec_ps<-idle_bf 128*32 128x512 bf16 x1 [1.22 <-issue]
```

The first f product of h starts at 11.12, 4.2 earlier, as forecast. The first h gains 6.0, 1.8 more. Of that 0.96 is PE's first pause without a wait, which stood among the g products before h and lies behind the o products now (13.92); no run separates the rest. With 2.6 in the first 16 steps and 0.6 back at the end it is 8, 4 more than forecast. That the preparation of v "hides behind PE's first steps" failed: DVE, then POOL, in the first step of the changed kernel:

```profile
12.10 0.50 DVE L354 SCALAR_TENSOR_TENSOR scan_in<-tf,c_half 128x4 f32<-128x4 f32 x1
...
12.64 0.67 DVE L358 TENSOR_TENSOR_SCAN pair_ps<-scan_in 128x12 f32<-128x12 f32 x1
```

```profile
11.86 1.41 POOL L579 TENSOR_TENSOR eye_sb<-eye_sb,a_row 128x256 f32<-128x256 f32 x2 [0.20 <-DMA eye_sb<-eye]
```

The activation of i and g ended at 12.47, so the scan could have run from 12.50 to 12.69; it ended at 13.31. By this estimate POOL cost the first h 0.6.

- **PE's new waits, nothing.** Right: in three steps the `rec_ps` product starts 0.10 to 0.14 later against h than before, in the third no later, and it costs nothing: with the waits gone (experiment 8) no step gets shorter by more than 0.003.
- **The pauses** were left as they are; they fell by 6 us, by luck of where the code's new length put them. 141 less 18, plus 4 and 6, less 1 for chunks that the start already holds, is 132; the spans differ by 132.9.

The slower rival, pauses of PE, was not seen. Its kind, an engine that stands still at places in its code, is there on DVE, and costs 20 us in all.

## What to carry to other kernels

When a change moves one engine's chain against another's, list what the other engine runs beside each instruction of the chain, at the new phase; instructions that never waited for each other can still hold each other. Read a duration that changes between equal instructions as a wait that no bracket shows, and test it by moving the neighbour. An edit's worth depends on the order in which edits are taken: here one semaphore gave 47 us put in alone and cost 77 taken out alone (some 24 of them pauses). And look for the longest instances of an instruction in the trace of before, at its start too: there the hold was 0.48 long, and not 0.035.

## What the runs showed of the hardware

- **A DVE instruction with both inputs in SBUF is held by a POOL instruction that started before it, and shows it as a longer span with no wait.** Where POOL's instruction had two inputs, the scan (0.192 alone) never ended earlier than 0.036 to 0.047 behind it: started 0.012 behind `drive` it took 0.227; 0.026 and 0.036 behind `decay`, 0.213 and 0.203; from 0.05 on, 0.192. The tf product was held to 0.021 behind the end of a bias sum of 0.32. h, one of whose inputs lies in PSUM, kept its 0.159 when `drive` started 0.00 to 0.01 before it. What is lost is the part of POOL's instruction that the DVE instruction doesn't cover by itself: 0 to 0.075 in the chunks, but 0.48 for the scan of the first step, and 1.02 in the run of experiment 4, whose first scan took 1.21 beside a `v_sb` product of 1.26. Where POOL's instruction had one input, the hold was weaker: started 0.018 behind the doubling of x, the tf product took 0.197 in place of 0.167, but ended 0.04 before it, and the scan, 0.051 behind `y_old`, kept its 0.192 and ended 0.01 before it. The Trainium skill (SBUF — State Buffer, Who interferes with whom) says that a DVE instruction with two SBUF inputs contends with a GpSimd instruction that reads SBUF, and that the order of issue decides which of the two waits. The traces agree on which instructions are held.
- **DVE pauses at fixed places of its code**, by which the instruction behind starts 0.13 to 0.38 us late in the middle of the loop and 0.68 at its branch. One instruction more in a chunk took two of three away, one wait more in a step made five of three.
